# Projections of two attention layers: keys, values and key transposes in PSUM banks of their own, the null key's columns beside them, null scores by GpSimd

## The chip, the cores and the metric

The kernel runs on the 8 cores of one Trainium2 chip. Each core computes one quarter of the rows of one of two batch entries, and the cores don't talk to each other. The metric is the time in device microseconds (us) of the slowest core; lower is better. PE is TensorE (matmul), DVE VectorE, ACT ScalarE, POOL GpSimd, SP SyncE, which here issues nearly all transfers.

## The reference: what is computed

Four residual layers over x (2 x 1024 x 256): a cosine attention (L0), a mixture of experts (L1), a plain attention with a given bias (L2) and a second cosine attention (L3). The part that matters is how an attention makes its operands (16 heads of 64, one key/value head shared by all):

```python
xn = ln(x, g_norm)                                  # per row
q  = (xn @ Wq).reshape(b, n, 16, 64)
k, v = split(xn @ Wkv)                              # 64 + 64 columns
k = concat([null_kv[0], k]); v = concat([null_kv[1], v])
if cosine:                                          # L0 and L3
    q, k = l2norm(q) * q_scale, l2norm(k) * k_scale
sim = einsum(q, k) * scale + concat([null_attn_bias, bias])
out = softmax(causal(mask(sim))) @ v                # then Wout, ln, residual
```

The score of a query against the null key is needed per row and head (array `NS`, 128 x 16 heads x 8 tiles). The kernel folds Wq and the null key into a 256 x 16 matrix `w_null`, so that xn @ w_null gives the unscaled null scores.

## The kernel before

The 1024 rows are 8 tiles of 128. An attention is three stages with a barrier of all engines between them: `project` (L0p, L2p; L3 uses `project_own`, which the diff does not touch), `attend` (L0a, L2a) and `merge`. A stage begins when every engine, SP and its queue of issues too, has come to its barrier.

`project` normalises x, turns each tile (`x_ps` to `xT`), multiplies it by Wkv into `q_ps` (two PSUM banks, the same that the queries use later) and evicts keys and values by ACT (`k_raw`, `v_raw`; semaphore `kv_taken`). DVE scales the keys and, with ACT, splits them into a high and a low f16 half in `k_halves`, which lies in the buffer `q2` of the first heads' queries. PE turns the halves (`turn_keys`) into `tr_ps`; ACT and DVE copy them to K1 and K2 (`place_keys`, which raises `emptied`). PSUM tensors before: `x_ps` 2 banks, `q_ps` 2, `tr_ps` 2.

**Cosine (L0p).** A software pipeline over 8 query tiles. PE: `products` (8 passes of 512 columns into `q_ps`, then the null columns) and `turn_q`. ACT: `roots`, `take_q` (null_raw and qs), `empty`, `high_halves`, `squares`. DVE: `low_halves`, `norms`, `scale` (rn, then qn), `empty`, `null_scores` (two operations of 128 x 16), `values` (largest value, split of the values in two iterations). `products(0)` waits for `kv_taken`, because it overwrites `q_ps`. SP stores each turned tile.

**Plain (L2p).** Eight pairs of heads. PE multiplies into `q_ps` and `tr_ps` in turn (`pair_ps`), ACT makes the high half (`pair_high`), DVE the low (`pair_low`). In program order PE does pair 0, `turn_keys`, then pairs 1 to 7, and at the end the null columns of all tiles; DVE does `keys`, `largest_value`, `place_keys`, then the pairs. SP issues per pair four stores of 64 x 1024 f16 (for pair 0 six copies into `q1` and `q2`) and one bias row of the next head (`load_second`): 6 + 7 x 4 + 8 = 42 issues. Ahead of the first one it waits for both `emptied`, since pair 0 is copied over `k_halves`:

```python
for j in range(PAIRS):
    if j == 0:
        for bank in range(2):
            sp.wait_ge(emptied[bank], 1)
    for ready, at_row, half in ((pair_split, 0, pair_hi), (pair_lo_ready, DH, pair_lo)):
        sp.wait_ge(ready, j + 1)
        ...                    # 2 stores each; 4 + 2 copies for pair 0
    load_second(sp, j)         # one bias row
```

Of the kernel before, what the change touches and what calls it, by code (L numbers as in the profile page):

```python
# [21 lines left out]
F16 = mybir.dt.float16  # L22
# [8 lines left out]
P = 128  # L31
# [543 lines left out]
def project(nc, keep, tag, cosine, prepared, qT_dram, first_q, q_stored, load_first, load_second):  # L575
# [39 lines left out]
    tr16 = tr_ps[:, :, :].bitcast(F16)  # L615
    ones_made = sem("ones_made")
# [36 lines left out]
    with nc.Block() as block:  # L653
# [28 lines left out]
        @block.gpsimd  # L682
        def _(pool):

            if not cosine:
                pool.memset(later[:, :], 0.0).then_inc(later_made, 1)
                pool.wait_ge(later_made, 1)
                pool.affine_select(out=later[:, :], in_=later[:, :], compare_op=ALU.is_ge, fill=-MASK, base=0,
                                   pattern=[[-1, P]], channel_multiplier=1).then_inc(later_made, 1)
                pool.wait_ge(later_made, 2)  # L690
            for bank in range(2):
                pool.wait_ge(emptied[bank], 1)
            pool.memset(q2[DH:P, :, :], MASK).then_inc(ones_made, 1)

        @block.vector
        def _(v):
# [24 lines left out]
            if cosine:  # L721
                v.wait_ge(null_std, 1)
                link(v.tensor_scalar(nks[:, 2:3], nks[:, 1:2], 1e-12, None, ALU.max))
                link(v.reciprocal(nks[:, 3:4], nks[:, 2:3]))
            else:
                link(v.memset(nks[:, 3:4], -1.0))
# [49 lines left out]
            def scale(t):  # L776

                v.wait_ge(nrm_ready, t + 1)
                v.tensor_scalar(rn[:, :], nrm[:, :], 1e-12, None, ALU.max).then_inc(chain, 1)
                v.wait_ge(chain, t * 2 + 1)  # L780
                v.reciprocal(rn[:, :], rn[:, :]).then_inc(chain, 1)
                v.wait_ge(chain, t * 2 + 2)

                wait(v, q_hi, t - 1)
                v.tensor_tensor(qn[:, t % 2, :, :], qs[:, t % 2, :, :], spread(rn[:, :], DH), ALU.mult).then_inc(qn_ready, 1)
# [13 lines left out]
            def null_scores(t):  # L799

                v.wait_ge(q_taken, t + 1)
                v.tensor_tensor(ns[:, :], null_raw[:, t % 2, :], rn[:, :], ALU.mult).then_inc(null_sum, 1)
                v.wait_ge(null_sum, t + 1)
                v.scalar_tensor_tensor(out=NS[:, :, t], in0=ns[:, :], scalar=nks[:, 3:4],
                                       in1=nb[:, :], op0=ALU.mult, op1=ALU.add).then_inc(null_done, 1)

# [5 lines left out]

            keys()
            largest_value()
            place_keys()
            if cosine:
                def values(t):
# [5 lines left out]
                pipelined(v, NQ, [(low_halves, 0), (norms, 1), (scale, 1), (empty, 0), (null_scores, 1), (values, 1)])  # L823
            else:
                for j in range(PAIRS):
                    pair_low(j)
                    if j == 1:
                        top_value()
                    if j == 3:
                        split_values()  # L830
                v.wait_ge(null_product, 1)
                v.scalar_tensor_tensor(out=NS[:, :, :].rearrange("p h t -> p t h"),
                                       in0=x_ps[:, 1, 0:NT * H].rearrange("p (t h) -> p t h", h=H), scalar=nks[:, 3:4],
                                       in1=repeat(nb[:, :], NT), op0=ALU.mult, op1=ALU.add).then_inc(null_done, 1)

        @block.scalar
        def _(a):
# [16 lines left out]
            kv = q_ps[:, :].rearrange("p (t n) -> p t n", t=NT)  # L854
            a.activation(k_raw[:, :, :], kv[:, :, 0:DH], ACT.Copy)
            a.activation(v_raw[:, :, :], kv[:, :, DH:2 * DH], ACT.Copy).then_inc(kv_taken, 1)
# [9 lines left out]
            def place_keys():  # L866

                a.wait_ge(turned[0], 1)
                a.activation(K1[:, :], tr16[:, 0, :], ACT.Copy).then_inc(emptied[0], 1)
# [50 lines left out]
            place_keys()  # L920
            if cosine:
                pipelined(a, NQ, [(high_halves, 0), (squares, 1), (roots, 1), (take_next_q, 2), (empty, 0)])
            else:
                for j in range(PAIRS):
                    pair_high(j)
                a.wait_ge(later_made, 2)
# [4 lines left out]
        def _(pe):  # L931
            def keys_and_values_of(t):
# [4 lines left out]
                place = key_place(t)  # L937
                for k in range(KD):
                    last = pe.matmul(q_ps[:, at(place, P)], xT_k[:, k, at(place, P)], Wk[:, k, :], start=k == 0, stop=k == KD - 1)
# [28 lines left out]
            def turn_keys():  # L968

                pe.wait_ge(k_lo, 1)  # L970
                for half in range(2):
                    for n in range(NT):
                        last = pe.transpose(tr16[:, half, at(n, P)], k_halves[:, half, n, :], ident16[:, :])
# [21 lines left out]
            def pair_products(j):  # L995

                if j == 0:
                    pe.wait_ge(kv_taken, 1)
                else:

                    for bank in range(2):
                        pe.wait_ge(emptied[bank], 1)
# [20 lines left out]
            else:  # L1023
                pair_products(0)
                turn_keys()
                for j in range(1, PAIRS):
                    pair_products(j)
                    if j == 1:
                        turn_value()
                    if j == 3:  # L1030
                        spread_value()
                for t in range(NT):
                    for k in range(KD):
                        last = pe.matmul(x_ps[:, 1, t * H:(t + 1) * H], xT[:, k, at(t, P)], w_null[:, k, :], start=k == 0, stop=k == KD - 1)
                last.then_inc(null_product, 1)
# [1114 lines left out]
def program(nc, t, out):  # L2150

    with ExitStack() as ctx:
        def sb(name, shape, dt=F32):
# [13 lines left out]

        keep["w"] = {
            "Wq": sb("Wq", [P, KD, H * DH]), "Wkv": sb("Wkv", [P, KD, 2 * DH]), "gcol": sb("gcol", [P, KD]),
            "qsr": sb("qsr", [P, DH]), "ksr": sb("ksr", [P, DH]), "nb": sb("nb", [P, H]),  # L2170
            "mask8": sb("mask8", [P, NT], U8), "maskf": sb("maskf", [P, NT]), "kf": sb("kf", [P, DH]), "null_kf": sb("null_kf", [P, DH]),
            "null_terms": sb("null_terms", [P, H, DH]), "w_null": sb("w_null", [P, KD, H]), "ones": sb("ones", [1, P]), "null_key": sb("null_key", [P, DH]),
# [164 lines left out]
```

## Time and profile before

| | |
|---|---|
| runs | 906.05, 930.82, 994.8 us; median 930.82 |
| profiled execution | 903.16 us, of which the slowest core's span is 901.4 |
| spans of the 8 cores | 889.9 to 901.4 us, granted clock 0.938 to 0.946 |
| busy share of the span | PE 87%, DVE 81%, ACT 65%, POOL 28% |
| POOL in the 40 slices | `0900001234443323280000003144443326001650` |
| DMA busy in the 40 slices | `5011234465432200200003749777677320116530` |

The shares are means over stages with different limits. The two strings show busy tenths in 40 equal slices of 22.5 us: L0p is about slices 3 to 5, L2p slices 21 and 22. What a change inside one stage is worth is read from the instructions in that stage and from which engine comes to the closing barrier last.

### The profile page before, as it was taken

To read this page: it belongs to the slowest core of one execution; us is meant where nothing else is said; L and a number is where in the kernel's file an instruction comes from. 1 tells how busy PE (TensorE), PEld (TensorE's weight loads), DVE (VectorE), ACT (ScalarE), POOL (GpSimd) and SP (SyncE) were. 2 spreads that over 40 slices of the span, in tenths; PEclk is the share of its full clock that TensorE was granted. 3 is DMA by queue.
4 is the path that set the end of the run, shared out by engine and by line. 5 is a ranking of instruction groups with operands and counts; after the bars stand their busy time and mean duration, and the time that the engine had idled before them with its cause. 6 is when DMAs were issued, how large, how long until landed. Compare 5 with 4: busy or idle time off the path is not lost. (4 is left out here: it accounts for less than half of the span.)

```text
span 901.4 us, 21793 instructions; the slowest of 8 cores (889.9 to 901.4 us)
## 1 busy us (share of the span) xinstructions
PE 783.8 (87%) x8084; PEld 606.2 (67%) x8084; DVE 729.0 (81%) x1594; ACT 586.2 (65%) x1276; POOL 251.6 (28%) x443
## 2 busy tenths in 40 slices
PE   5768859999999979689996988999999988657995
PEld 2325436788888869468885467788888878435775
DVE  7855878999999968576695468899999969576994
ACT  2345768999999956121103368999999942357992
POOL 0900001234443323280000003144443326001650
PEclk9889978999999999799998989999999999769997
DMA  5011234465432200200003749777677320116530
GB/s 131 0 25 31 70 94 119 113 141 124 132 84 84 43 1 1 59 0 1 1 1 105 204 115 261 231 235 226 230 240 230 115 57 2 47 48 169 167 109 12
DMA packets 75817, 91.43 MB, mean 101 GB/s; under 512 B 31620, under 2 KB 53024, under 8 KB 75712
## 3 DMA queue, kind: packets, MB, share of 16 engines
q1 hardware_dynamic: 74672, 89.00, 34.9%
q8 instruction: 64, 1.05, 0.5%
q10 hardware_dynamic: 1040, 1.05, 0.4%
q14 instruction: 41, 0.34, 0.1%
HBM read 79.89 MB, written 9.35 MB: 99 GB/s over the span
## 5 line engine op out<-in xcount | busy, mean ns | idle before, releaser
L1567 DVE CUSTOM_DVE_ANT_0 L2a_prob<-L2a_s_ps,L_bias,NS 128x512 f32<-128x512 f32 (+7 forms) x128 | 101.6, 811 | 8.7 <-PE L2a_s_ps L1506 6.9
L1567 DVE CUSTOM_DVE_ANT_0 L0a_prob<-L0a_s_ps,L_bias,NS 128x512 f32<-128x512 f32 (+7 forms) x128 | 101.4, 811 | 4.2 <-PE L0a_s_ps L1506 4.2
L1605 ACT ACTIVATE L2a_prob<-L2a_prob,L2a_ext 128x512 f32<-128x512 f32 (+7 forms) x128 | 98.6, 772 | 6.3 <-DVE L2a_ext L1567 6.1
L1518 PE MATMUL L0a_t_ps<-ident,L0a_prob 128*128 128x128 f32 x576 | 101.1, 281 | 0.5 <-ACT L0a_prob L1605 0.5
L1605 ACT ACTIVATE L0a_prob<-L0a_prob,L0a_ext 128x512 f32<-128x512 f32 (+7 forms) x128 | 98.7, 772 | 4.1 <-DVE L0a_ext L1567 3.9
L1518 PE MATMUL L2a_t_ps<-ident,L2a_prob 128*128 128x128 f32 x576 | 100.4, 280 | 0.5 <-ACT L2a_prob L1605 0.5
L1576 DVE SCALAR_TENSOR_TENSOR L2a_pT_lo<-L2a_t_ps,L2a_pT_hi 128x512 f16<-128x512 f32 x144 | 94.7, 685 | 3.1 <-ACT L2a_pT_hi L1614 2.9
L1576 DVE SCALAR_TENSOR_TENSOR L0a_pT_lo<-L0a_t_ps,L0a_pT_hi 128x512 f16<-128x512 f32 x144 | 94.8, 685 | 2.9 <-ACT L0a_pT_hi L1614 2.7
L1614 ACT ACTIVATE L2a_pT_hi<-L2a_t_ps 128x512 f16<-128x512 f32 x144 | 83.4, 590 | 5.2 <-PE L2a_t_ps L1518 4.0
L1614 ACT ACTIVATE L0a_pT_hi<-L0a_t_ps 128x512 f16<-128x512 f32 x144 | 81.9, 587 | 2.3 <-PE L0a_t_ps L1518 1.4
L1518 PEld LDWEIGHTS L0a_t_ps<-ident,L0a_prob 128*128 128x128 f32 x576 | 65.6, 142 | 5.9 <-ACT L0a_prob L1605 1.0
L1534 PE MATMUL L2a_o_ps<-V,L2a_pT_hi 128*128 128x64 f16 x576 | 65.8, 193 | 4.1 <-issue 2.6
L1534 PE MATMUL L0a_o_ps<-V,L0a_pT_hi 128*128 128x64 f16 x576 | 65.7, 193 | 2.2 <-ACT L0a_o_sb L1624 0.7
L1518 PEld LDWEIGHTS L2a_t_ps<-ident,L2a_prob 128*128 128x128 f32 x576 | 64.8, 141 | 1.6 <-ACT L2a_prob L1605 1.2
L1536 PE MATMUL L2a_o_ps<-V,L2a_pT_lo 128*128 128x64 f16 x576 | 65.7, 193 | 0.0
L1535 PE MATMUL L2a_o_ps<-V,L2a_pT_hi 128*128 128x64 f16 x576 | 65.7, 193 | 0.0
L1536 PE MATMUL L0a_o_ps<-V,L0a_pT_lo 128*128 128x64 f16 x576 | 65.6, 193 | 0.0
L1535 PE MATMUL L0a_o_ps<-V,L0a_pT_hi 128*128 128x64 f16 x576 | 65.6, 193 | 0.0
L1502 PE MATMUL L2a_s_ps<-K,L_first_q 128*128 128x512 f16 x192 | 62.7, 331 | 3.2 <-PEq L105 1.6
L1502 PE MATMUL L0a_s_ps<-K,L_first_q 128*128 128x512 f16 x192 | 62.2, 333 | 3.0 <-PEq L105 2.2
L1506 PE MATMUL L2a_s_ps<-K,L_first_q 128*128 128x512 f16 x192 | 62.5, 330 | 0.0
L1506 PE MATMUL L0a_s_ps<-K,L_first_q 128*128 128x512 f16 x192 | 61.2, 332 | 0.0
(487 smaller groups left out, 2390.3 us busy)
## 6 DMA issues: line engine op xcount, KB each, us to landing
L_bias<-table SPq DMA_DIRECT2D x32, 512.0 KB, 4.8
L_bias<-in_fside_16xSxS SPq DMA_DIRECT2D x16, 512.0 KB, 7.1
L_first_q<-qT SPq DMA_DIRECT2D x28, 256.0 KB, 3.9
L_bias<-in_fside_16xSxS SPq DMA_DIRECT2D x16, 448.0 KB, 6.0
L_bias<-in_fside_16xSxS SPq DMA_DIRECT2D x16, 384.0 KB, 7.3
qT<-O SPq DMA_DIRECT2D x10, 512.0 KB, 3.8
L_bias<-in_fside_16xSxS SPq DMA_DIRECT2D x16, 320.0 KB, 4.8
L_bias<-in_fside_16xSxS SPq DMA_DIRECT2D x16, 256.0 KB, 4.1
```

Source lines behind the costliest of these rows:

```text
L1502: pe.matmul(out[:, c:c + w], q1[b][:, r * P:(r + 1) * P], K1[:, keys + c:keys + c + w], start=True, stop=False)
L1506: last = pe.matmul(out[:, c:c + w], q2[b][:, r * P:(r + 1) * P], K2[:, keys + c:keys + c + w], start=False, stop=True)
L1518: last = pe.transpose(t_ps[bank][:, j * P:(j + 1) * P], prob[u % 2][:, i * P:(i + 1) * P], ident[:, :])
L1534: pe.matmul(sums, hi, v_hi, start=c == 0, stop=False)
L1535: pe.matmul(sums, hi, v_lo, start=False, stop=False)
L1536: last = pe.matmul(sums, lo, v_hi, start=False, stop=c == key_tiles[r] - 1)
L1567: v.tensor_tensor_reduce(out=prob[par][:, at:at + n], in0=score_tile(p), in1=src, scale=unscale, scalar=NS[:, u, r:r + 1], op0=ALU.add, op ...
L1576: v.scalar_tensor_tensor(out=pT_lo[slot][:, :], in0=t_ps[bank][:, :], scalar=P_SCALE, in1=pT_hi[slot][:, :], op0=ALU.mult, op1=ALU.subtrac ...
L1605: a.activation(prob[par][:, at:at + n], prob[par][:, at:at + n], ACT.Exp, bias=ext[par][:, r:r + 1], scale=-1.0, accum_out=rsum[u % 3][:, ...
L1614: a.activation(pT_hi[slot][:, :], t_ps[bank][:, :], ACT.Copy, scale=P_SCALE).then_inc(hi_ready, 1)
```

## The change

New PSUM tensor `kv_ps` (2 banks). Keys and values are multiplied into it, 4 tiles of 128 columns a bank for the cosine layer. In the plain layer each tile's product is 144 columns wide (128 of Wkv and the 16 of `w_null`, which now lie side by side in one tensor), 3 tiles a bank, the last two tiles in `tr_ps`. The turned keys go to `kv_ps` too. The evictions of keys and values are 2 + 2 (cosine) or 3 + 3 (plain) operations instead of 1 + 1. In the cosine layer POOL makes the null scores (three operations a tile). In the plain layer DVE makes them with three operations ahead of the evictions, the null products at the end go, and `turn_keys`, `place_keys`, `turn_value`, `spread_value`, `top_value` and `split_values` stand two pairs later.

```diff
+    kv_ps = ps("kv_ps", [P, 2, ONE_BANK])
+    wide = 2 * DH + (0 if cosine else H)
+    kv_banks = [kv_ps[:, 0, :], kv_ps[:, 1, :]] + ([] if cosine else [tr_ps[:, 0, :]])
+    per_bank = ONE_BANK // wide
...
-        rn = sb("rn", [P, H])
+        rn = sb("rn", [P, 2, H])
...
@@ gpsimd, cosine, behind the memset of q2
+                for t in range(NQ):
+                    wait(pool, null_done, t)
+                    pool.wait_ge(q_taken, t + 1)
+                    pool.wait_ge(rn_ready, t + 1)
+                    pool.tensor_tensor(ns[:, :], null_raw[:, t % 2, :], rn[:, t % 2, :], ALU.mult).then_inc(null_sum, 1)
+                    pool.wait_ge(null_sum, 2 * t + 1)
+                    pool.tensor_scalar(ns[:, :], ns[:, :], nks[:, 3:4], None, ALU.mult).then_inc(null_sum, 1)
+                    pool.wait_ge(null_sum, 2 * t + 2)
+                    pool.tensor_tensor(NS[:, :, t], ns[:, :], nb[:, :], ALU.add).then_inc(null_done, 1)
@@ vector
-                v.tensor_copy(K2[:, :], tr16[:, 1, :]).then_inc(emptied[1], 1)
+                v.tensor_copy(K2[:, :], kv16[:, 1, :]).then_inc(emptied[1], 1)
...
+            if not cosine:
+                v.wait_ge(kv_product, 1)
+                for part in kv_parts:
+                    first, n, _ = part
+                    last = v.scalar_tensor_tensor(out=NS[:, :, first:first + n].rearrange("p h t -> p t h"),
+                                                  in0=kv_of(part, 2 * DH, wide), scalar=-1.0, in1=repeat(nb[:, :], n),
+                                                  op0=ALU.mult, op1=ALU.add)
+                last.then_inc(null_done, 1)
             keys()
             largest_value()
-            place_keys()
             if cosine:
+                place_keys()
...
-                pipelined(v, NQ, [(low_halves, 0), (norms, 1), (scale, 1), (empty, 0), (null_scores, 1), (values, 1)])
+                pipelined(v, NQ, [(low_halves, 0), (norms, 1), (scale, 1), (empty, 0), (values, 1)])
             else:
                 for j in range(PAIRS):
                     pair_low(j)
-                    if j == 1:
+                    if j == 2:
+                        place_keys()
+                    if j == 3:
                         top_value()
-                    if j == 3:
+                    if j == 5:
                         split_values()
@@ scalar
+            if not cosine:
+                a.wait_ge(null_done, 1)
+            for raw, at_col in ((k_raw, 0), (v_raw, DH)):
+                for part in kv_parts:
+                    first, n, _ = part
+                    last = a.activation(raw[:, first:first + n, :], kv_of(part, at_col, at_col + DH), ACT.Copy)
@@ tensor, products(t) of the cosine layer
-                if t == 0:
-                    pe.wait_ge(kv_taken, 1)
@@ tensor, plain layer
                 pair_products(0)
-                turn_keys()
+                pe.wait_ge(kv_taken, 1)
                 for j in range(1, PAIRS):
                     pair_products(j)
-                    if j == 1:
+                    if j == 2:
+                        turn_keys()
+                    if j == 3:
                         turn_value()
...
-                        last = pe.matmul(x_ps[:, 1, t * H:(t + 1) * H], xT[:, k, at(t, P)], w_null[:, k, :], start=k == 0, stop=k == KD - 1)
```

SP's code is the same in both. Three places show the moved order.

PE in L2p, before: from the last products of keys and values (`Wkv`) over the pairs of heads (`Wq`, 128x512) and the turned keys (`L_first_q` holds `k_halves`) to the null columns.

```order
L939 MATMUL L2p_q_ps<-Wkv,L2p_xT 128x128 x6
L1007 MATMUL L2p_q_ps<-L2p_xT,Wq 128x512 x4
L973 MATMUL L2p_tr_ps<-ident,L_first_q 128x128 x16
L1007 MATMUL L2p_tr_ps<-L2p_xT,Wq 128x512 x4
L979 MATMUL L2p_x_ps<-ident,L2p_vmx 1x128
L1007 MATMUL L2p_q_ps<-L2p_xT,Wq 128x512 x4
L1007 MATMUL L2p_tr_ps<-L2p_xT,Wq 128x512 x4
L984 MATMUL L2p_x_ps<-L2p_vtop,ones 128x1
L1007 MATMUL L2p_q_ps<-L2p_xT,Wq 128x512 x4
L1007 MATMUL L2p_tr_ps<-L2p_xT,Wq 128x512 x4
L1007 MATMUL L2p_q_ps<-L2p_xT,Wq 128x512 x4
L1034 MATMUL L2p_x_ps<-w_null,L2p_xT 128x16 x16
```

The same place after the change:

```order
L970 MATMUL L2p_kv_ps<-Wkv_null,L2p_xT 128x144 x2
L970 MATMUL L2p_tr_ps<-Wkv_null,L2p_xT 128x144 x4
L1031 MATMUL L2p_q_ps<-L2p_xT,Wq 128x512 x4
L1031 MATMUL L2p_tr_ps<-L2p_xT,Wq 128x512 x4
L1031 MATMUL L2p_q_ps<-L2p_xT,Wq 128x512 x4
L1003 MATMUL L2p_kv_ps<-ident,L_first_q 128x128 x16
L1031 MATMUL L2p_tr_ps<-L2p_xT,Wq 128x512 x4
L1009 MATMUL L2p_x_ps<-ident,L2p_vmx 1x128
L1031 MATMUL L2p_q_ps<-L2p_xT,Wq 128x512 x4
```

The turned keys stand behind pair 2 instead of pair 0, and nothing stands behind pair 7.

DVE in L2p, before: from the low half of the keys (L741) over the largest value (`vmx`) and the copy of the turned keys to K2 (L747) to the first pairs (L810).

```order
L741 SCALAR_TENSOR_TENSOR L_first_q<-L2p_k_raw,L_first_q 128x8x64
L751 TENSOR_REDUCE L2p_vmx<-L2p_v_raw 128x1
L752 TENSOR_REDUCE L2p_vmx<-L2p_v_raw 128x1
L753 TENSOR_SCALAR L2p_vmx<-L2p_vmx 128x1
L754 TENSOR_TENSOR L2p_vmx<-L2p_vmx 128x1
L747 COPY K<-L2p_tr_ps 128x1024
L810 SCALAR_TENSOR_TENSOR O<-L2p_q_ps,O 128x1024
L810 SCALAR_TENSOR_TENSOR O<-L2p_tr_ps,O 128x1024
```

The same place after the change, from the last of the three operations that make the null scores (`NS`), which stand ahead of everything on the keys:

```order
L835 SCALAR_TENSOR_TENSOR NS<-L2p_tr_ps,nb 128x2x16
L763 TENSOR_TENSOR L2p_k_raw<-L2p_k_raw,kf 128x512
L764 CAST L_first_q<-maskf 128x8x64
L766 SCALAR_TENSOR_TENSOR L_first_q<-L2p_k_raw,L_first_q 128x8x64
L776 TENSOR_REDUCE L2p_vmx<-L2p_v_raw 128x1
L777 TENSOR_REDUCE L2p_vmx<-L2p_v_raw 128x1
L778 TENSOR_SCALAR L2p_vmx<-L2p_vmx 128x1
L779 TENSOR_TENSOR L2p_vmx<-L2p_vmx 128x1
L828 SCALAR_TENSOR_TENSOR O<-L2p_q_ps,O 128x1024
L828 SCALAR_TENSOR_TENSOR O<-L2p_tr_ps,O 128x1024
L828 SCALAR_TENSOR_TENSOR O<-L2p_q_ps,O 128x1024
L772 COPY K<-L2p_kv_ps 128x1024
```

The copy to K2, which raises `emptied[1]`, has moved behind the low halves of pairs 0, 1 and 2.

DVE in L0p, before: one iteration, the one in which the values are split too (from rn to the low half of the next tile, L790).

```order
L781 RECIPROCAL L0p_rn<-L0p_rn 128x16
L785 TENSOR_TENSOR L0p_qn<-L0p_qs,L0p_rn 128x1024
L797 COPY O<-L0p_tr_ps 128x1024
L802 TENSOR_TENSOR L0p_ns<-L0p_null_raw,L0p_rn 128x16
L804 SCALAR_TENSOR_TENSOR NS<-L0p_ns,L0p_nks,nb 128x16
L765 TENSOR_SCALAR v_back<-L0p_x_ps 128x1
```

After the change the same iteration reads:

```order
L807 RECIPROCAL L0p_rn<-L0p_rn 128x16
L811 TENSOR_TENSOR L0p_qn<-L0p_qs,L0p_rn 128x1024
L823 COPY O<-L0p_tr_ps 128x1024
L790 TENSOR_SCALAR v_back<-L0p_x_ps 128x1
L791 RECIPROCAL L0p_vmx<-L0p_x_ps 128x1
```

The two small operations on the null scores have left DVE.

## Rows read from the trace of the kernel before

**Rows 1.** Timeline, end of L2p: start, us, engine, line, out<-in, [idle <-releaser]

```profile
521.01 4.30 PE L1034 MATMUL L2p_x_ps<-w_null,L2p_xT 128*128 128x16 f32 x32
...
525.35 0.45 DVE L832 SCALAR_TENSOR_TENSOR NS<-L2p_x_ps,L2p_nks,nb 128x128 f32<-128x128 f32 x1 [1.85 <-PE L2p_x_ps L1034]
526.84 1.28 ACT L1605 ACT_TABLE_LOAD   x1 [4.21 <-PEq L105]
```

**Rows 2.** Timeline, L2p from the keys' eviction to the second pair

```profile
489.62 0.60 ACT L855 ACTIVATE L2p_k_raw<-L2p_q_ps 128x512 f32<-128x512 f32 x1 [0.96 <-PE L2p_q_ps L939]
...
490.81 0.69 DVE L738 TENSOR_TENSOR L2p_k_raw<-L2p_k_raw,kf 128x512 f32<-128x512 f32 x1 [3.44 <-ACT L2p_v_raw L856]
490.85 3.67 PE L1007 MATMUL L2p_q_ps<-L2p_xT,Wq 128*128 128x512 f32 x8 [1.27 <-ACT L2p_v_raw L856]
...
494.95 0.16 DVE L754 TENSOR_TENSOR L2p_vmx<-L2p_vmx 128x1 f32<-128x1 f32 x1
...
495.45 0.69 DVE L747 COPY K<-L2p_tr_ps 128x1024 f16<-128x1024 f16 x1 [0.34 <-PE L2p_tr_ps L973]
...
496.29 3.67 PE L1007 MATMUL L2p_tr_ps<-L2p_xT,Wq 128*128 128x512 f32 x8 [0.87 <-DVE K L747]
...
496.98 1.23 DVE L810 SCALAR_TENSOR_TENSOR O<-L2p_q_ps,O 128x1024 f16<-128x1024 f32 x1 [0.83 <-ACT O L911]
...
501.05 1.23 DVE L810 SCALAR_TENSOR_TENSOR O<-L2p_tr_ps,O 128x1024 f16<-128x1024 f32 x1 [2.85 <-ACT O L911]
```

**Rows 3.** Timeline of SP's queue in L2p, its first and last issues

```profile
497.04 0.50 SPq L676 DMA_DIRECT2D L_first_q<-O  x1
...
503.85 0.58 SPq L236 DMA_DIRECT2D L_bias<-in_fside_16xSxS  x1
...
524.68 0.58 SPq L236 DMA_DIRECT2D L_bias<-in_fside_16xSxS  x1
```

**Rows 4.** One line's issues: count, ns min/median/max, first and last start

```profile
L674 SPq DMA_DIRECT2D qT<-O x28: 445/596/1259, 501.4 to 524.0; - x28
```

**Rows 5.** Timeline, one steady tile of L0p, ACT and DVE

```profile
103.22 0.22 ACT L889 ACTIVATE L0p_nrm<-L0p_ss 128x16 f32<-128x16 f32 x1 [1.48 <-DVE L0p_ss L774]
...
105.91 0.25 DVE L804 SCALAR_TENSOR_TENSOR NS<-L0p_ns,L0p_nks,nb 128x16 f32<-128x16 f32 x1
106.83 1.23 DVE L790 SCALAR_TENSOR_TENSOR L0p_xT_k<-L0p_qn,L0p_xT_k 128x1024 f16<-128x1024 f32 x1 [0.67 <-ACT L0p_xT_k L897]
...
109.22 0.21 ACT L889 ACTIVATE L0p_nrm<-L0p_ss 128x16 f32<-128x16 f32 x1 [1.48 <-DVE L0p_ss L774]
```

**Rows 6.** Timeline, DVE in the L0p tile that splits the values

```profile
92.51 0.17 DVE L802 TENSOR_TENSOR L0p_ns<-L0p_null_raw,L0p_rn 128x16 f32<-128x16 f32 x1
...
92.86 0.15 DVE L765 TENSOR_SCALAR v_back<-L0p_x_ps 128x1 f32<-128x1 f32 x1
...
94.84 1.22 DVE L790 SCALAR_TENSOR_TENSOR L0p_xT_k<-L0p_qn,L0p_xT_k 128x1024 f16<-128x1024 f32 x1
```

**Rows 7.** Timeline, L0p from the last turned tile to the turned keys

```profile
72.56 0.38 ACT L851 ACTIVATE L0p_xT<-L0p_x_ps 128x256 f32<-128x256 f32 x1
...
74.97 3.67 PE L963 MATMUL L0p_q_ps<-Wq,L0p_xT 128*128 128x512 f32 x8 [1.27 <-ACT L0p_v_raw L856]
...
79.54 0.16 ACT L876 ACTIVATE L0p_null_raw<-L0p_x_ps 128x16 f32<-128x16 f32 x1
...
80.41 1.07 PE L973 MATMUL L0p_tr_ps<-ident,L_first_q 128*128 128x128 f16 x16 [1.42 <-DVE L_first_q L741]
```

**Rows 8.** Groups of POOL by form: busy us, mean ns | idle before

```profile
L171 POOL TENSOR_TENSOR w_null<-null_terms 128x16 f32<-128x16 f32 x6 | 1.3, 214 | 0.5
L156 POOL TENSOR_SCALAR nb<-nb 128x16 f32<-128x16 f32 x3 | 1.0, 348 | 0.3
```

**Rows 9.** Timeline of PE, two groups of 16 transposes that follow idle time

```profile
131.58 1.89 PE L992 MATMUL L0p_tr_ps<-ident,L0p_xT_k 128*128 128x128 f16 x16 [3.59 <-DVE L0p_xT_k L790]
...
795.13 1.07 PE L1344 MATMUL L3p_tr_ps<-ident,L_first_q 128*128 128x128 f16 x16 [3.26 <-DVE L_first_q L1180]
```

More of the change, by code:

```diff
@@ L615, in project, with kv_of @@
     tr16 = tr_ps[:, :, :].bitcast(F16)
+    kv_ps = ps("kv_ps", [P, 2, ONE_BANK])
+    kv16 = kv_ps[:, :, :].bitcast(F16)
+    wide = 2 * DH + (0 if cosine else H)
+    kv_banks = [kv_ps[:, 0, :], kv_ps[:, 1, :]] + ([] if cosine else [tr_ps[:, 0, :]])
+    per_bank = ONE_BANK // wide
+    kv_parts = [(first, min(per_bank, NT - first), kv_banks[first // per_bank]) for first in range(0, NT, per_bank)]
+    def kv_of(part, a, b):
+        first, n, bank = part
+        return bank[:, 0:n * wide].rearrange("p (t n) -> p t n", n=wide)[:, :, a:b]
     ones_made = sem("ones_made")
@@ L778, in scale @@
                 v.wait_ge(nrm_ready, t + 1)
[L779 to L782, printed above, removed]
+                wait(v, null_done, t - 1)
+                v.tensor_scalar(rn[:, t % 2, :], nrm[:, :], 1e-12, None, ALU.max).then_inc(chain, 1)
+                v.wait_ge(chain, t + 1)
+                v.reciprocal(rn[:, t % 2, :], rn[:, t % 2, :]).then_inc(rn_ready, 1)
+                v.wait_ge(rn_ready, t + 1)
                 wait(v, q_hi, t - 1)
-                v.tensor_tensor(qn[:, t % 2, :, :], qs[:, t % 2, :, :], spread(rn[:, :], DH), ALU.mult).then_inc(qn_ready, 1)
+                v.tensor_tensor(qn[:, t % 2, :, :], qs[:, t % 2, :, :], spread(rn[:, t % 2, :], DH), ALU.mult).then_inc(qn_ready, 1)
             def low_halves(t):
@@ L853, in _ @@
             a.wait_ge(kv_product, 1)
-            kv = q_ps[:, :].rearrange("p (t n) -> p t n", t=NT)
-            a.activation(k_raw[:, :, :], kv[:, :, 0:DH], ACT.Copy)
-            a.activation(v_raw[:, :, :], kv[:, :, DH:2 * DH], ACT.Copy).then_inc(kv_taken, 1)
+            if not cosine:
[4 more added lines that the diff above has]
+                    last = a.activation(raw[:, first:first + n, :], kv_of(part, at_col, at_col + DH), ACT.Copy)
+            last.then_inc(kv_taken, 1)
             if cosine:
@@ L868, in place_keys @@
                 a.wait_ge(turned[0], 1)
-                a.activation(K1[:, :], tr16[:, 0, :], ACT.Copy).then_inc(emptied[0], 1)
+                a.activation(K1[:, :], kv16[:, 0, :], ACT.Copy).then_inc(emptied[0], 1)
             def take_q(t):
@@ L937, in keys_and_values_of @@
                 place = key_place(t)
+                out = kv_banks[place // per_bank][:, at(place % per_bank, wide)]
                 for k in range(KD):
-                    last = pe.matmul(q_ps[:, at(place, P)], xT_k[:, k, at(place, P)], Wk[:, k, :], start=k == 0, stop=k == KD - 1)
+                    last = pe.matmul(out, xT_k[:, k, at(place, P)], keep["w"]["Wkv_null"][:, k, 0:wide],
+                                     start=k == 0, stop=k == KD - 1)
                 if t == NT - 1:
@@ L972, in turn_keys @@
                     for n in range(NT):
-                        last = pe.transpose(tr16[:, half, at(n, P)], k_halves[:, half, n, :], ident16[:, :])
+                        last = pe.transpose(kv16[:, half, at(n, P)], k_halves[:, half, n, :], ident16[:, :])
                     last.then_inc(turned[half], 1)
@@ L995, in pair_products @@
             def pair_products(j):
[L997 to L1002, printed above, removed]
                 wait(pe, pair_lo_ready, j - 1)
@@ L1024, in _ @@
                 pair_products(0)
-                turn_keys()
+                pe.wait_ge(kv_taken, 1)
                 for j in range(1, PAIRS):
                     pair_products(j)
-                    if j == 1:
+                    if j == 2:
+                        turn_keys()
+                    if j == 3:
                         turn_value()
-                    if j == 3:
+                    if j == 5:
                         spread_value()
-                for t in range(NT):
-                    for k in range(KD):
-                        last = pe.matmul(x_ps[:, 1, t * H:(t + 1) * H], xT[:, k, at(t, P)], w_null[:, k, :], start=k == 0, stop=k == KD - 1)
-                last.then_inc(null_product, 1)
     sc.close()
```

26 lines of the change are left out of this document (10 added, 16 removed).

## The prediction

> **What bounds the kernel now.** The profile page comes first. PE is busy 87% of the span and DVE 81%, but the diff touches only two stages, L0p and L2p, so those shares don't price it, and the chain that ended last, which the page follows back from the last instruction, lies wholly in L3's merge. I therefore read each stage's timeline and ask which engine comes to its closing barrier last.
>
> In L2p the last work is PE's null columns, 4.30 us, and the one DVE operation that turns them into `NS`; it ends at 525.80 (525.35 + 0.45), and the next stage's first instruction starts at 526.84, 1.04 later [rows 1]. Close behind is SP: its last issue starts at 524.68 and ends at 525.26 [rows 3]. Its first is at 497.04. In the stretch from 497.04 to 504.43 it issues 12 times without a pause, so one issue occupies SP for 7.39 / 12 = 0.616 us [rows 3], which agrees with the median of 596 ns of one store [rows 4]. The stage has 42 such issues: 42 x 0.616 = 25.9 us. Of the 28.2 us between SP's first and last issue, 25.9 are thus work. SP has only 2.3 us to spare, and against the stage's end 0.5 more: its first issue may come 2.9 us later (525.80 - 25.9 = 499.9) before SP alone sets the end. No busy share shows that, as issues are not counted as busy.
>
> In L0p a tile takes 6.00 us, from one norm's root to the next (103.22 to 109.22) [rows 5]. DVE waits 0.67 us for ACT's high halves directly behind its null scores, and ACT waits 1.48 us for DVE's norms [rows 5]. The loop is a ring: ACT's chain to the high halves, then DVE's low halves and norms. The null scores lie beside it, not in it.
>
> **L0p, part by part.** Taking the two null operations off DVE lengthens its wait of 0.67 us and moves nothing in a steady tile. Only the tile in which DVE also splits the values has no wait ahead of the low half [rows 6]; there 0.35 us go (92.51 to 92.86): **-0.35**. On POOL the three operations take about 0.21 + 0.35 + 0.21 = 0.78 us, by POOL's own rows of this width [rows 8]; ACT needs the result only one tile later, which gives it nearly 6 us. If that cover were gone, every tile would pay what sticks out. `products(0)` no longer waits 1.27 us for the evictions, but nobody waits for it: ACT takes its result without idling, after its work on the keys [rows 7]. So that part costs and gains nothing. The evictions are 2 + 2 operations of 256 columns instead of 1 + 1 of 512. One of 256 takes 0.38 [rows 7], one of 512 0.60. DVE is released 1.19 after the first of two starts (489.62 to 490.81) [rows 2]; less about 0.1 for the hop the two took 1.09, so the second starts 0.11 before the first ends: 4 x 0.38 - 3 x 0.11 = 1.19 instead of 1.09, **+0.10**, on the chain of the keys. L0p together: -0.25.
>
> **L2p, the delay of the first store.** SP's code is unchanged, so it still waits for both `emptied` before its first issue. What raises them now stands behind pair 2. I follow the chain to it.
> 1. Products of keys and values are ready at 489.62 [rows 2]. The last 12 passes become 16 columns wider; a pass of 512 takes 3.67 / 8 = 0.46 [rows 2], so 16 columns cost 0.014: +0.17, 489.79.
> 2. DVE makes the null scores first, three operations of 48 or 32 columns. The trace has 0.25 for 16 columns [rows 5] and 0.45 for 128 [rows 1]; between them 0.31 each, 0.93 (bounds 0.75 and 1.35). ACT waits for that with its evictions, and behind ACT wait all the work on the keys and PE's pair 1.
> 3. Six evictions of 192 or 128 columns, by the same two rows 0.33 and 0.27 each: 1.86 less 5 x 0.11 = 1.31 instead of 1.09, +0.22 (bounds +0.1 and +0.8). DVE begins on the keys at 490.81 + 0.17 + 0.93 + 0.22 = 492.13.
> 4. From there to the end of the largest value DVE needs 4.30 us (490.81 to 495.11) [rows 2]: 496.43. Then the low half of pair 0, 1.23: 497.66.
> 5. PE has done pairs 0 and 1 by 497.13 (489.79 + 2 x 3.67) and waits for that low half, as pair 2 uses the same banks: it starts at 497.7. From a pair's start on PE to the end of its low half the trace has 5.99 us (496.29 to 501.05 + 1.23) [rows 2]: 503.7. The turned keys are ready by then (one pair and 1.07 us of transposes after 497.7), and DVE copies them in 0.69 [rows 2]: 504.4, and SP begins at 504.5.
>
> That is 7.5 us later than 497.04, where 2.9 are free. **SP ends at 504.5 + 25.9 = 530.4** instead of the stage ending at 525.80: **+4.6**. The bounds: the start from 503.9 (short null scores and evictions) to 505.8, an issue from 0.596 to 0.616 (25.0 to 25.9): the stage ends between 528.9 and 531.7, +3.1 to +5.9.
>
> What the change saves here, the 4.30 us of null columns and the wait of 1.27, goes to PE, which would finish early: pairs come every 3.53 us ((521.01 - 496.29) / 7) [rows 1, 2], so 497.7 + 6 x 3.53 + 1.07 = 519.9, and the last low half at 519.9 - 3.53 + 5.99 = 522.4. SP is then still 8 us from its end. SP's last bias row is issued 5.1 us later too; it is for the next stage's second head, and as that stage itself starts 4.6 later, the work of its first head hides it: cost nothing, and at most 0.5 without that cover.
>
> **The sum** is made against the profiled execution: 903.16 - 0.25 + 4.6 = 907.5, so **908**. The runs shown lie above that execution, 906.05, 930.82 and 994.8; the median is 27.7 above it.
>
> **Rivals.**
> *SP keeps up.* If back-to-back issues are cheaper than 0.616, SP isn't last. For: the quickest store took 445 ns [rows 4]; 42 of these are 18.7, and 504.5 + 18.7 = 523.2 lies below the end of pair 7's stores at 522.4 + 3 x 0.445 = 523.7. The stage then ends 2.1 earlier: 903.16 - 0.25 - 2.1 = 900.8. Against: 12 issues in a row took 0.616 each. Chance 0.12. The Trainium skill (DMA: Bandwidth & Descriptors, Anatomy of one DMA — SWDGE (gpsimd) path) puts about 50 ns on the sequencer's dispatch of a transfer, for GpSimd's path; as an estimate 42 would be 2.1 us, SP would end with the last low half near 522.6, and the time would be 899.7. The rows on SP's own queue disagree by a factor of twelve, so I keep them.
>
> *TensorE's clock falls at the head of L0p.* `products(0)` moves forward by 1.27 us, so PE's idle time ahead of the turned keys grows from 1.42 [rows 7] to about 2.8. After 3.26 idle such transposes still took 1.07, after 3.59 they took 1.89 [rows 9], the lower level (1.2 instead of 2.4 GHz). If it falls, the transposes cost 0.82 more and the next products up to 3.67 more, all on the chain to tile 0: up to +4.5, typically +3, 910.5. Chance 0.15.
>
> *POOL holds DVE up.* Its operations start when rn is ready, as does DVE's qn. If they block it fully, a tile grows by up to 0.78: 8 x 0.78 = 6.2, 913.7. Against: DVE's wait of 0.67 absorbs most. Chance 0.07. The Trainium skill (SBUF — State Buffer, Who interferes with whom) says that a DVE instruction with two SBUF inputs and a GpSimd one that reads SBUF lock each other out for a whole instruction, which qn and the low half would meet; by it the time is at most that same 913.7, and no row of before shows the two side by side in L0p.
>
> *POOL becomes L0p's bound*, the case on the other side. ACT's `take_q` waits for POOL's null scores; if one tile's three operations and their semaphores took over about 6 us, each excess would be paid 8 times. To lose 2% (18 us) a tile would have to take 8.3 us on POOL, where the rows give 0.78 [rows 8]: about 921. Chance 0.02.
>
> **How the numbers follow.** The forecast (SP last, +3.1 to +5.9) has 0.62; its own range is 906 to 909. The rivals hold 0.12, 0.15, 0.07 and 0.02, and 0.02 is left. The range starts at 900, so that the case in which SP keeps up is inside, and takes in 910.5 and 913.7. Its top is set by the repeated runs: a median as far above a profiled execution as that of before, moved by 4.4, is 935. All cases but the last lie within 2% of before (18 us), about what a measurement of this kernel can tell from no change: faster 0.01, same 0.95, slower 0.04.
>
> **What would show it.** SP's first issue in L2p about 14 us behind the start of the keys' eviction (504.5 - 490.7, against 7.4 before) and no pause until its last; PE and DVE idle for about 8 us before the stage's barrier; L2p 4 to 5 us longer; a tile of L0p still 6.00 us. It is wrong if SP starts well before that, if its issues are closer than 0.6 us, if the six evictions hold back pair 1, or if L0p's tile changes its length.

## The result and the profile after

The changed kernel takes 1.0088 times as long as the kernel before (95% interval 1.0062 to 1.0114): about 8.0 us more (5.6 to 10.3). Its median over 20 runs is 916.73 us, that of the 20 runs of the kernel before beside it 907.58. In some executions cores show a lower granted clock and the program takes longer; the ratio leaves such executions out and the medians don't, so 916.73 / 907.58 is more than 1.0088. The profiled execution took 910.1 us; the slowest core's span in it is 908.3, where before it was 901.4.

To see where the time went I cut the span at ACT's table loads, which stand at the stages' starts, and average over the 8 cores (lowest and highest in brackets):

| stretch, us | before | after | difference | forecast |
|---|---|---|---|---|
| L0p | 72.27 (72.04–72.41) | 73.89 (73.28–74.81) | +1.6 | -0.25 |
| L0a and the head of its merge L0m, to the load for the norm's root | 203.9 (203.6–205.9) | 205.2 (203.6–205.8) | +1.3 | 0 |
| L0m's rest and the experts | 139.0 | 139.8 | +0.8 | 0 |
| L2p | 47.73 (46.83–48.20) | 52.07 (51.61–52.39) | +4.3 | +4.6 |
| L2a to the start of L3's attention | 276.7 | 276.3 | -0.4 | 0 |

The third and the fifth stretch vary by more than their difference from core to core, and so do the two that the table leaves out: what lies ahead of L0p (-0.9 on the mean) and behind the start of L3's attention (-0.5). Three stretches thus carry 7.2 us, close to the 8. L2p carries the largest part, nearly as forecast. The losses in the two others were not in the sum.

**L2p.** SP's queue and ACT's closing table load on core 1, the slowest (the columns as in [rows 1]; they answer to [rows 1, 3]):

```profile
506.47 0.50 SPq L691 DMA_DIRECT2D L_first_q<-O  x1
...
528.84 2.40 SPq L689 DMA_DIRECT2D qT<-O  x4
531.28 0.58 SPq L236 DMA_DIRECT2D L_bias<-in_fside_16xSxS  x1
```

```profile
533.09 1.28 ACT L1627 ACT_TABLE_LOAD   x1 [9.42 <-PEq L105]
```

SP issues its 42 transfers from 506.47 to 531.86 without a pause, 25.39 / 42 = 0.605 us each, and the stage ends with the last one. PE and DVE on the same core (answering to [rows 2]):

```profile
491.20 1.14 PE L970 MATMUL L2p_tr_ps<-Wkv_null,L2p_xT 128*128 128x144 f32 x8
492.18 3.60 PE L1031 MATMUL L2p_q_ps<-L2p_xT,Wq 128*128 128x512 f32 x8
...
499.78 3.70 PE L1031 MATMUL L2p_q_ps<-L2p_xT,Wq 128*128 128x512 f32 x8 [0.57 <-DVE O L828]
503.32 1.06 PE L1003 MATMUL L2p_kv_ps<-ident,L_first_q 128*128 128x128 f16 x16
...
518.62 3.60 PE L1031 MATMUL L2p_tr_ps<-L2p_xT,Wq 128*128 128x512 f32 x8
533.13 0.59 PE L1524 MATMUL L2a_s_ps<-K,L_first_q 128*128 128x512 f16 x1 [10.92 <-PEq L105]
```

```profile
492.38 0.36 DVE L835 SCALAR_TENSOR_TENSOR NS<-L2p_kv_ps,nb 128x48 f32<-128x48 f32 x2 [2.62 <-PE L2p_tr_ps L970]
492.62 0.20 DVE L835 SCALAR_TENSOR_TENSOR NS<-L2p_tr_ps,nb 128x32 f32<-128x32 f32 x1
494.29 0.69 DVE L763 TENSOR_TENSOR L2p_k_raw<-L2p_k_raw,kf 128x512 f32<-128x512 f32 x1 [1.47 <-ACT L2p_v_raw L883]
...
505.72 0.68 DVE L772 COPY K<-L2p_kv_ps 128x1024 f16<-128x1024 f16 x1
...
523.31 1.22 DVE L828 SCALAR_TENSOR_TENSOR O<-L2p_tr_ps,O 128x1024 f16<-128x1024 f32 x1 [2.21 <-ACT O L939]
```

DVE copies the turned keys at 505.72, and SP starts as that ends. PE ends at 522.22 and idles 10.92 us; DVE's last low half ends at 524.53, 7.3 us ahead of SP's end. The null columns of [rows 1] are gone from the end and bring nothing.

**L0p.** PE, from the last products of keys and values (answering to [rows 7]), on core 1:

```profile
72.23 3.60 PE L993 MATMUL L0p_q_ps<-Wq,L0p_xT 128*128 128x512 f32 x8
75.67 0.52 PE L995 MATMUL L0p_x_ps<-Wkv_null,L0p_xT 128*128 128x16 f32 x4
79.20 1.30 PE L1003 MATMUL L0p_kv_ps<-ident,L_first_q 128*128 128x128 f16 x16 [3.02 <-DVE L_first_q L766]
80.29 5.15 PE L993 MATMUL L0p_q_ps<-Wq,L0p_xT 128*128 128x512 f32 x8
```

`products(0)` follows without a wait, and the idle time ahead of the turned keys is 3.02 us where it was 1.42. The transposes behind it take 1.30 on this core and 1.89 on the seven others, where before they took 1.07 on all; the next products take 4.23 to 5.86 on the 8 cores, where before they took 3.65. In the stretch view of this core the granted clock is 1.00 (the upper level, 2.4 GHz) during `products(0)`, 0.81 over the transposes and 0.50 (the lower level, 1.2 GHz) from 80.3 to 83.0:

```profile
72.20:76.20 4.00, 3.98 (x14) 1.97 (x13) 1.45 (x4) 2.05 (x6) 0.00 (x0) 1.00 0.00 0
79.20:80.30 1.10, 1.10 (x17) 1.10 (x17) 1.06 (x2) 0.65 (x2) 0.00 (x0) 0.81 0.00 0
80.30:83.00 2.70, 2.70 (x6) 1.15 (x5) 2.21 (x5) 1.52 (x2) 1.44 (x1) 0.50 0.00 0
```

(Columns: window, its length, busy time of PE, PEld, DVE, ACT, POOL with counts, granted clock, DMA share, GB/s.)

Further on in the same stage, ACT's roots, one a tile (answering to [rows 5]):

```profile
83.11 0.21 ACT L917 ACTIVATE L0p_nrm<-L0p_ss 128x16 f32<-128x16 f32 x1 [1.29 <-DVE L0p_ss L799]
...
90.29 0.22 ACT L917 ACTIVATE L0p_nrm<-L0p_ss 128x16 f32<-128x16 f32 x1 [1.48 <-DVE L0p_ss L799]
...
97.34 0.22 ACT L917 ACTIVATE L0p_nrm<-L0p_ss 128x16 f32<-128x16 f32 x1 [1.85 <-DVE L0p_ss L799]
...
103.34 0.22 ACT L917 ACTIVATE L0p_nrm<-L0p_ss 128x16 f32<-128x16 f32 x1 [1.47 <-DVE L0p_ss L799]
```

The steady tile is still 6.00 us (97.34 to 103.34). The tile that splits the values takes 7.05; before, it took 7.41. The first tile takes 7.18 here and 6.82 on the mean of the cores; before, 5.49. POOL's three operations of one tile (answering to [rows 8]):

```profile
91.17 1.17 POOL L716 TENSOR_TENSOR L0p_ns<-L0p_null_raw,L0p_rn 128x16 f32<-128x16 f32 x1 [5.28 <-DVE L0p_rn L807]
92.44 0.33 POOL L718 TENSOR_SCALAR L0p_ns<-L0p_ns,L0p_nks 128x16 f32<-128x16 f32 x1
92.85 0.23 POOL L720 TENSOR_TENSOR NS<-L0p_ns,nb 128x16 f32<-128x16 f32 x1
```

**L0m.** The head of the merge behind L0a, PE on core 0 of the kernel before and of the changed one:

```profile
330.91 3.32 PE L1753 MATMUL L0m_t_ps<-ident,O 128*128 128x128 f32 x16 [2.97 <-PEq L105]
...
335.52 0.28 PE L1763 MATMUL L0m_y_ps<-Wout_lo,L0m_oT_hi 128*128 128x256 f32 x1
```

```profile
328.53 3.65 PE L1775 MATMUL L0m_t_ps<-ident,O 128*128 128x128 f32 x16 [2.97 <-PEq L105]
...
333.28 0.41 PE L1785 MATMUL L0m_y_ps<-Wout_lo,L0m_oT_hi 128*128 128x256 f32 x1
```

The idle time is the same 2.97. The transposes run at the lower level for most or all of their length in both (1.94 us is what they take in run 8, where the clock stays up); the products behind them take 0.28 in one and 0.41 in the other. The granted clock over the products is 1.00 in the kernel before (334.3 to 338.0 us) and 0.50 in the changed one (332.2 to 336.5). The clock comes back before these products in the kernel before (on 7 of 8 cores) and after them in the changed one (on 7 of 8). The stretch is 203.6 in the first case and 205.3 to 205.9 in the second.

### The profile page after: what moved, and what is told of

It is laid out like the page before. It is cut to its first block and busy times, and to the rows that moved or that the text cites. A ratio compares the mean times of both kernels' runs of the same rounds, so it can differ in the third digit from the quotient of the medians.

```text
span 908.3 us, 21750 instructions; the slowest of 8 cores (894.2 to 908.3 us)
## 1 busy us (share of the span) xinstructions
PE 786.3 (87%) x8052; PEld 609.5 (67%) x8052; DVE 723.1 (80%) x1579; ACT 586.6 (65%) x1282; POOL 264.4 (29%) x467
```

## The experiments

The theory behind them: SP's late start makes L2p longer, and TensorE's clock makes L0p and L0m longer. The rivals: POOL's operations or the split evictions for L0p, PE's or DVE's own work for L2p, something inside L0a for L0m. Of runs 1 to 4, 7 and 8 the lengths of the stages are read, as they were executed once or twice each; runs 5, 6 and 9 to 12 were timed over 12 or 13 executions beside 23 of the kernel before, and their number is the ratio to it, with its 95% interval.

**1. The changed kernel, products(0) waits again.**

```diff
                 wait(pe, q_taken, t)
+                if t == 0:
+                    pe.wait_ge(kv_taken, 1)
```

> The changed kernel with one wait put back: in L0p products(0) waits for kv_taken again, as before the change. Theory (TensorE's clock falls in the 3.0 us of idle time that the early products leave ahead of the turned keys): the idle time goes back to 1.4 us, the 16 transposes take 1.07 instead of 1.89 us, the next products 3.65 instead of 4.2 to 5.9, and L0p falls from 73.9 (mean of the 8 cores) to about 72.0, which is before (72.3) less the 0.35 of the null scores plus 0.1 of the evictions. Rival (the split evictions or POOL's null scores cost the 1.6 us): L0p stays at 73.9. L2p stays at 52.1 by both.

L0p is 72.17 and L0a with the merge's head 203.6 on seven cores, 204.2 on one. PE on core 1:

```profile
73.25 3.67 PE L995 MATMUL L0p_q_ps<-Wq,L0p_xT 128*128 128x512 f32 x8 [1.39 <-ACT L0p_v_raw L883]
...
78.66 1.07 PE L1005 MATMUL L0p_kv_ps<-ident,L_first_q 128*128 128x128 f16 x16 [1.39 <-DVE L_first_q L766]
79.57 3.65 PE L995 MATMUL L0p_q_ps<-Wq,L0p_xT 128*128 128x512 f32 x8
```

The transposes and the products behind them take 1.07 and 3.65 again, on all 8 cores. Both losses hang on this one wait; whether by the idle time or by the overlap with the evictions is the next run's question.

**2. The changed kernel, no wait, but filled idle time.** Three products of 512 columns, whose result nobody uses, stand behind `products(0)`.

```diff
             def turn_keys():
+                if cosine:
+                    pe.wait_ge(kv_taken, 1)
+                    for _ in range(3):
+                        pe.matmul(x_ps[:, 0, :], xT[:, 0, at(0, P)], W[:, 0, 0:ONE_BANK], start=True, stop=True)
                 pe.wait_ge(k_lo, 1)
```

> The changed kernel with products(0) as early as there, and three filler matmuls of 512 columns (6 passes, about 2.6 us) behind it into a PSUM bank that nobody reads then; their result is thrown away. Theory (idle time lets the clock fall): PE's idle time ahead of the turned keys is about 0.4 us, the transposes take 1.07 us and L0p about 72.0, though products(0) is still early. Rival (what costs is that products(0) runs beside the evictions of keys and values): L0p stays at 73.9.

L0p is 72.28 and L0a with the merge's head 203.6 on seven cores again, with the turned keys at 1.07 and `products(1)` at 3.65 on all cores. `products(0)` is as early as in the change, so its overlap with the evictions is not the cause; the idle time is.

**3. The changed kernel, the keys' halves in a buffer of their own** in the plain layer, so that SP has nothing to wait for but pair 0.

```diff
-    k_halves = q2[:, :, :].rearrange("p a (t n) -> p a t n", n=P)
+    k_halves = (q2 if cosine else sb("k_halves", [P, 2, S], F16))[:, :, :].rearrange("p a (t n) -> p a t n", n=P)
...
-                    if j == 0:
-                        for bank in range(2):
-                            sp.wait_ge(emptied[bank], 1)
```

> The changed kernel, where in L2p the key halves have a buffer of their own instead of q2, so that SP need not wait for the turned keys to be emptied. Theory (SP's late first issue sets L2p's end): SP's first issue comes with pair 0's high half, about 16.4 us into the stage instead of 25.8, its 42 issues end behind pair 7, and L2p falls from 52.1 to about 46.8, below the 47.7 of before. Rival (the null scores and the six evictions ahead of the keys hold the pairs back): L2p stays above 51. L0p stays at 73.9.

SP starts 4.8 us behind the products of keys and values (14.1 in the changed kernel, 7.5 before), pauses between pairs again, and L2p is 46.1 to 46.9 on four cores. On the four others, whose granted clock over the span was about 0.90, it is 50.7 to 51.4. L0p stays at 73.8: the two losses are independent.

**4. The kernel before, SP held back.**

```diff
                             sp.wait_ge(emptied[bank], 1)
+                        sp.wait_ge(pair_lo_ready, 3)
```

> The kernel before, with one wait added: in L2p SP waits for the low half of pair 2 ahead of its first issue. Nothing else is changed. Theory: SP's first issue moves from 18 to about 26.8 us into the stage, its 42 issues of 0.60 us end at about 52.2, and L2p grows from 47.7 to about 53.3. Rival (SP has slack, and its issues go faster when they stand in a row): L2p stays within 1 us of 47.7. L0p stays at 72.3.

L2p is 54.02 (53.2 to 54.9), 0.7 more than expected, as an issue took 0.617 us (25.93 / 42) and not 0.60. SP starts 16.39 us behind the products of keys and values, 2.3 later than in the changed kernel, and L2p is 1.95 longer than there. SP's last row and the stage's end on core 0:

```profile
527.11 0.59 SPq L236 DMA_DIRECT2D L_bias<-in_fside_16xSxS  x1
```

```profile
528.92 1.28 ACT L1606 ACT_TABLE_LOAD   x1 [10.71 <-PEq L105]
```

One semaphore on SP alone, with the code of PE, ACT and DVE as before, brings a loss that follows SP's start, and taking the wait away (run 3) removes the loss.

**5 and 6, in rounds: both repairs, and products(0) alone.** The edits are those of runs 1 and 3.

> The changed kernel with two edits: products(0) waits for the evictions again, and in the plain layer the keys' halves have a buffer of their own, so that SP's first copies wait for nothing but pair 0. If the two causes named so far (SP's start, TensorE's clock behind the longer idle time) are the whole loss, L0p is about 72.1 us, L0a 203.6 and L2p 46.5, that is 0.2 and 1.2 us less than before, and the time 0.997 to 1.000 of the kernel before. If a third cause is left (POOL's operations, transfers that collide), the time stays above that of the kernel before by more than 1 us, 1.002 or more, though these three stages are as short as that.

0.9985 (0.9955 to 1.0014). L0p is 72.02 and L0a with the merge's head 203.6 on all cores, L2p 46.3 to 46.8 on four; on the four others, at a granted clock of 0.91 over the span, it is 50.5 to 51.8. No third cause is left that these rounds can tell.

> The changed kernel with one edit: products(0) waits for the evictions again, timed in rounds. Clock theory: of the 8.0 us that the change costs, 1.6 in L0p and 1.3 in L0a go, 5 us stay, so 1.0055 of the kernel before. If the stages' gain is given back elsewhere in the program, it stays at 1.0088.

1.0016 (0.9986 to 1.0045). That shows the gain of this one wait, but lies below both numbers: L2p, still 52.14 here, should alone give 1.0048. Runs 11 and 12 take that up.

**7. The changed kernel, null scores back on DVE** in the cosine layer. They are the two operations of the kernel before again:

```diff
-                    pool.tensor_tensor(ns[:, :], null_raw[:, t % 2, :], rn[:, t % 2, :], ALU.mult).then_inc(null_sum, 1)
...
-                pipelined(v, NQ, [(low_halves, 0), (norms, 1), (scale, 1), (empty, 0), (values, 1)])
+                pipelined(v, NQ, [(low_halves, 0), (norms, 1), (scale, 1), (empty, 0), (null_scores, 1), (values, 1)])
```

> The changed kernel with the cosine layer's null scores back on DVE (two operations a tile), all else as changed. If POOL's operations are hidden, as the prediction has it, only the tile that splits the values gets 0.35 us longer: L0p 74.2 where the changed kernel has 73.9, a tile 6.00. If POOL's operations hold DVE up, L0p gets shorter, by up to 8 times what they cost a tile, below 73.5. L2p stays at 52.1.

L0p is 74.58 (73.9 to 75.2), more than the 74.2 expected and not less. Its parts stand below: the tile with the split takes 7.40 instead of 7.05, as expected, and a steady tile 6.00, but for one on cores 3 and 5, which takes 6.93; on core 3 the granted clock goes to its lower level once more in it, from 98.3 to 101.7 us. These two cores make the 0.24 by which the rest is longer. POOL's operations cost L0p nothing that this run shows, and taking two operations off DVE brings 0.35 once.

L0a with the merge's head is 203.4 to 204.0 on three cores here and 205.1 to 205.6 on five, though `products(0)` is as early as in the changed kernel.

| L0p in parts, mean of 8 cores, us | before | after | run 1 | run 7 |
|---|---|---|---|---|
| table load to the keys' first eviction | 10.38 | 10.56 | 10.51 | 10.64 |
| from there to the first root | 10.58 | 11.04 | 10.69 | 10.99 |
| first tile, root to root | 5.49 | 6.82 | 5.49 | 6.87 |
| tile that splits the values | 7.41 | 7.05 | 7.05 | 7.40 |
| rest | 38.41 | 38.43 | 38.44 | 38.67 |

**8. The changed kernel, PE kept busy at the end of L0a** by eight products, whose result nobody uses, while it would wait for the barrier.

```diff
             for g in range(GROUPS - LAG, GROUPS):
                 weigh(H - 1, g)
+            if cosine and not own:
+                for _ in range(8):
+                    pe.matmul(t_ps[0][:, :], q1[(H - 1) % 2][:, 0:P], K1[:, 0:ONE_BANK], start=True, stop=True)
```

> The changed kernel with eight products of 512 columns, whose result nobody uses, behind PE's last work in L0a, in the time in which PE idles ahead of the merge's first transposes (2.97 us). If the 1.7 us that L0a and the head of the merge lost are TensorE's clock at that place, L0a with the merge's head is 203.6 us again on all cores, where the changed kernel has 205.3 to 205.8 on seven, and L0p stays at 73.9. If they were lost inside L0a (work on the scores, transfers of queries), it stays at 205.5.

The stretch is 202.5 to 202.7 on all 8 cores, with L0p still 73.93. PE on core 0:

```profile
334.56 1.94 PE L1778 MATMUL L0m_t_ps<-ident,O 128*128 128x128 f32 x16 [1.24 <-PEq L105]
...
338.30 0.28 PE L1788 MATMUL L0m_y_ps<-Wout_lo,L0m_oT_hi 128*128 128x256 f32 x1
```

The transposes take 1.94 instead of 3.65 (3.32 before). So the loss is the clock at the merge's head, and 203.6 to 202.6 says that 1 us was lost so in the kernel before too; run 10 tries that.

**9 and 10, in rounds: the three edits together, and the filled kernel before.**

> The changed kernel with three edits: products(0) waits again, the keys' halves have their own buffer in the plain layer, and eight products of 512 columns fill PE's idle time behind its last work in L0a. If the stage lengths measured one by one add up: L0p 72.1 (-0.2 against before), L0a with the merge's head 202.6 (-1.0), L2p 46.5 (-1.2), so 0.997 of the kernel before. If transfers or the slowest core's chance take it back: 1.000.

0.9967 (0.9930 to 1.0004); L0p 72.05, L0a with the merge's head 202.7, L2p 46.27 (45.4 to 46.6). The stages add up as expected; the interval just includes no change. It has the lowest ratio of the kernels timed here, but its interval overlaps those of runs 5 and 10.

> The kernel before with the filling products behind L0a alone. If TensorE's clock falls in the merge's head of the kernel before too, as the step from 203.6 to 202.6 in the filled changed kernel suggests, L0a is 202.6 on all cores and the time 0.9985 to 0.999 of the kernel before. If that step came from the change, L0a stays at 203.6 and the time at 1.000.

0.9980 (0.9956 to 1.0004), which just includes no change; the stretch is 202.7 on seven cores, 202.0 on one, where the kernel before had 203.6 on seven.

**11 and 12, in rounds: does a longer L2p reach the end?** Run 4's kernel and run 6's again.

> The kernel before with SP's first issue in L2p held back behind the low half of pair 2, timed in rounds. L2p gets 6.3 us longer on the mean of the cores (47.7 to 54.0), nothing else changes. If a longer L2p reaches the end of the program in full, the time is 1.0070 of the kernel before. If a part is caught up later (the next stage's loads, the slowest core's chance), it is under 1.005.

1.0099 (1.0060 to 1.0138), which holds the 1.0070 expected.

> The changed kernel with products(0) waiting again, a second time, beside the run with SP held back, because the first interval (0.9986 to 1.0045) lay below the 1.0048 that L2p's 4.3 us alone should give. If L2p's length reaches the end in full, 1.005; if a part is caught up, under 1.004, and the other run stays below its 1.0070 too.

1.0041 (1.0010 to 1.0072), which holds 1.0048. With both, the longer L2p reaches the end of the program in full, as far as these intervals tell; run 6 was low by chance or by something these runs do not show.

## Why the prediction was right and wrong

**L2p was right**, in sign, place and size: +4.3 where +4.6 was forecast. By the chain's own steps, from the products of keys and values being ready:

| L2p, mean of 8 cores, us | before | after | change | forecast |
|---|---|---|---|---|
| stage start to products ready | 10.75 | 11.12 | +0.4 | +0.17 |
| products ready to SP's first issue | 7.46 | 14.13 | +6.7 | +7.3 |
| SP's first issue to the end of its last | 28.20 | 25.58 | -2.6 | -2.3 |

The first line differs from core to core by more than its change (10.0 to 11.3 before). The null scores were mis-sized: they hold the evictions back 0.54 us, not 0.93 (ACT's first eviction starts 0.58 behind the products where it was 0.04). The evictions (1.37 from the first one's start to DVE's release, against the forecast 1.31 and 0.1 for the hop), the keys to the largest value (494.29 to 498.59, the 4.30 forecast), pair 2 to SP's start (6.69 against 6.8) and an issue (0.603 to 0.615 on the 8 cores, against 0.616) held. The rival "SP keeps up" is refuted: 42 issues in a row took 25.6, not 18.7. The Trainium skill (DMA: Bandwidth & Descriptors, Anatomy of one DMA — SWDGE (gpsimd) path) puts about 50 ns on the dispatch of a transfer on GpSimd's path; on SP's queue an issue took 0.603 us or more. That the earlier end of PE brings nothing was right: PE idles 10.92 us.

**L0p was wrong.** The step that failed is this: `products(0)` "no longer waits 1.27 us for the evictions, but nobody waits for it ... So that part costs and gains nothing." It is true that nobody waits for its result, but PE's idle time moved with it, from ahead of `products(0)` to ahead of the turned keys. The rows to see it stood in [rows 7, 9], and the rival "TensorE's clock falls" names the mechanism, the place and the transposes' 0.82 us, at a chance of 0.15 and a typical +3. It came on all 8 cores, with 1.7 us in L0p, not 3: 0.35 ahead of the first root (11.04 less run 1's 10.69) and 1.33 in the first tile (6.82 less 5.49). What misled me is one row, the transposes in L3p that took 1.07 behind 3.26 us [rows 9]; I took it for evidence that 2.8 us would be harmless. It was read on one core and one row too short. The next 16 transposes on the same core of the kernel before:

```profile
796.96 1.86 PE L1328 MATMUL L3p_tr_ps<-ident,L3p_xT_k 128*128 128x128 f16 x16
```

The granted clock is 1.00 over the first group (795.13 to 796.20) and 0.50 over this one (796.96 to 798.82). On all 8 cores of that execution the second group took 1.86 to 1.87, and on four of them the first one took 1.14 to 1.35. So the clock fell behind these 3.26 us too, only a moment later.

**The merge's head was not foreseen.** Nothing in it was changed; the prediction put no term there. It costs 1.3 us, and run 8 shows that it is the clock at that place. That it goes with what happens at `products(0)`, some 250 us ahead, is shown by runs 1, 2, 5 and 6, in which the stretch falls back to 203.6 on nearly all cores, and by run 3, where it stays at 205.3 or more. Early products alone don't decide it, as run 7 shows. In the changed kernel and in runs 3 and 7, 24 cores in all, the stretch is 203.4 to 204.0 on four: on two of them the first tile of L0p took longest (8.06 and 8.08), the two others are those with the tile of 6.93. On the other 20 it is 205.1 or more. How the one place acts on the other is not shown: the idle time is 2.97 to 3.01 in all of them, and only the moment at which the clock falls or comes back differs.

**The small terms.** DVE's -0.35 held (7.41 to 7.05, and back to 7.40 in run 7). The evictions' +0.10 held: from the keys' first eviction to the turned keys it is 6.77 us in run 1 and 6.67 before. What is left of L0p's +1.6, about 0.2, lies ahead of that eviction, where single cores differ by over 1 us (10.2 to 11.4). POOL's first operation took 1.17 instead of 0.21, so a tile's three take 1.9 us and not 0.78; ACT needs them a tile later, the cover of nearly 6 us was enough, and the conclusion stood. The rivals on POOL are refuted by the steady tile of 6.00 and by run 7.

The sum went from 903.16 to 907.5 where the profiled execution has 910.1: the missing 2.6 us are close to the 1.9 of L0p (+1.6 against -0.25) and the 1.3 of the merge's head, less 0.3 in L2p. That they match so well is partly luck, as these are two single executions, and stretches that the change leaves alone differ by several us from core to core. Over all runs the change costs 5.6 to 10.3 us, and the forecast of +4.4 lies below that. The median of 916.73 lies between the 900 and 935 of the prediction's range, but the top of that range was set by the spread of the runs and not by these two losses.

## What to carry to other kernels

Removing a wait of TensorE need not remove its idle time; here it moved it. Look at which work the idle time comes to stand ahead of, and what the engine's clock does there, even where nobody waits for the work that became earlier. When a row is to show that an idle time is harmless, read the rows behind it too, and the other cores. Count a queue's issues: a wait ahead of a train of N transfers has only as much slack as the stage's length less N times one issue, and no busy share shows it. A buffer shared by two uses puts a wait between them; giving the keys' halves their own bought 5.8 us of this stage (52.07 to 46.27).

## What the runs showed of the hardware

- After 3.02 us without work TensorE's clock went to its lower level on all 8 cores at the head of L0p, ahead of the turned keys or among them (1.89 on seven, 1.30 on one), where 1.07 is the time at the upper level. Behind 3.26 us in L3p of the kernel before it fell too, in the first group of 16 transposes on four cores (1.14 to 1.35) and behind that group on the four others (1.07, then 1.86 to 1.87). With 1.39 us, or with the idle time filled, the transposes at the head of L0p took 1.07 on all 8 cores (runs 1, 2, 6 and 9).
- After the same 2.97 us it came back at different moments, on 7 of 8 cores before the products of the merge's head in one kernel and behind them in the other. Eight products without a use, 1.24 to 1.27 us of idle time left, held it up on all 24 cores of runs 8, 9 and 10 (1.94 us for the transposes) and took 0.9 us off that stretch (203.6 to 202.7 in run 10).
- A POOL operation of 128x16 that takes 0.21 us alone [rows 8] took 1.17 beside DVE's product of two SBUF inputs (from 91.17, DVE's `qn` lasting from 91.04 to 92.26), in seven of the eight tiles on every core; in the fourth tile it started 0.5 us behind `qn` and took 0.81. DVE's stayed at 1.22 to 1.23. The Trainium skill (SBUF — State Buffer, Who interferes with whom) says that a VectorE instruction with two SBUF inputs contends with a GpSimd one that reads SBUF, that the lock is exclusive, and that the order of issue decides who blocks. The trace agrees: DVE's starts first, POOL's comes 0.13 us or more later and always ends 0.08 behind DVE's, and DVE loses nothing.
